# Neighbour sums begin with zeros written on chip; x comes in tile by tile with the attention

**Trace summary.** The page is one execution under the profiler, slowest core; times in us unless marked ns, Lnnn a source line. Parts: engine busy times, 40 slices in busy tenths (PEclk is TensorE's granted clock), DMA queues, the critical chain, the costliest instruction groups (busy, mean ns, idle before and its releaser), DMA issues. The chain is left out here.

```text
span 4720.3 us, 53006 instructions
## 1 busy us (share of the span) xinstructions
PE 3948.2 (84%) x12283; PEld 1920.8 (41%) x12284; DVE 2336.8 (50%) x5086; ACT 626.4 (13%) x1106; POOL 2713.0 (57%) x2908
## 2 busy tenths in 40 slices
PE   4878878787878558989899999989799994888886
PEld 2124444444444323333333333333355552666665
DVE  7874434343444215555555555555444447655554
ACT  5001111111111000000000000000011111244443
POOL 0667777777777416777777777777100003355654
PEclk7569989898989779999999999999899997999999
DMA  0011111111111157777777777777211112366665
GB/s 17 5 55 46 37 46 37 46 37 46 37 46 37 33 182 208 215 216 216 212 215 214 216 216 212 216 214 216 95 60 62 56 56 116 64 112 113 114 112 94
DMA packets 261991, 536.53 MB, mean 114 GB/s; under 512 B 75143, under 2 KB 112775, under 8 KB 259566
## 3 DMA queue, kind: packets, MB, share of 16 engines
q0 software_dynamic: 166912, 409.24, 33.6%
q1 hardware_dynamic: 94958, 126.12, 7.8%
HBM read 430.06 MB, written 105.11 MB: 113 GB/s over the span
## 5 line engine op out<-in xcount | busy, mean ns | idle before, releaser
L871 POOL DMA_INDIRECT rows<-h_dram,idx x1216 | 1164.3, 958 | 437.0 <-issue 291.9
L955 PE MATMUL sums<-rows,onehot 128*128 128x512 f32 x2432 | 1215.4, 620 | 189.3 <-DMA rows<-h_dram,idx 134.4
L548 POOL DMA_INDIRECT recs_dram<-ring_r,ring_i x960 | 932.9, 972 | 308.9 <-issue 282.9
L955 PEld LDWEIGHTS sums<-rows,onehot 128*128 128x128 f32 x2432 | 406.3, 189 | 987.9 <-DMA rows<-h_dram,idx 447.8
L906 DVE TENSOR_TENSOR y<-y,sums 128x512 f32 x608 | 417.2, 686 | 683.1 <-PE sums L955 672.7
L888 DVE TENSOR_SCALAR onehot<-iota_f,dw 128x128 f32<-128x128 f32 x1226 | 370.0, 356 | 0.0
L1039 POOL TENSOR_TENSOR rstd<-mv,half 128x4 f32<-128x4 f32 x16 | 16.1, 1009 | 524.5 <-DVE mv L1060 524.5
L1468 POOL DMA_INDIRECT out<-w,idx_r x136 | 216.8, 1594 | 153.6 <-DMA out<-w,idx_r 130.0
L1046 ACT ACTIVATE pr<-logit 128x32 f32<-128x32 f32 x16 | 3.7, 229 | 2058.9 <-DVE logit L1090 2058.9
L1172 PE MATMUL up<-tT,w 128*128 128x512 f32 x512 | 253.1, 658 | 0.0
L1184 PE MATMUL down<-mix,hT 128*128 128x512 f32 x512 | 231.5, 596 | 5.9 <-ACT hT L1051 5.9
(11 more groups left out here) (290 smaller groups left out, 5028.4 us busy)
## 6 DMA issues: line engine op xcount, KB each, us to landing
rows<-h_dram,idx POOLq DMA_INDIRECT x1216, 3.7
xin<-in_x SPq DMA_DIRECT2D x17, 1024.0 KB, 7.2
qT_sb<-qT_dram SPq DMA_DIRECT2D x65, 256.0 KB, 4.2
qT_dram<-qT SPq DMA_DIRECT2D x16, 1024.0 KB, 5.2
h_dram<-h_sb POOLq DMA_DIRECT2D x16, 1024.0 KB, 4.8
y<-in_x SPq DMA_DIRECT2D x8, 2048.0 KB, 22.8
yn_dram<-dst_w SPq DMA_DIRECT2D x64, 256.0 KB, 2.1
out<-y SPq DMA_DIRECT2D x16, 1024.0 KB, 4.3
```

What stands on the lines that cost most here:

```text
L548: pool.indirect_dma_start(out=A["recs"][:, :], out_offset=bass.IndirectOffsetOnAxis(ap=ring_i[:, h, c:c + 1], axis=0), in_=ring_r[:, h, c, ...
L871: pool.indirect_dma_start(out=rows[:, slot, :], out_offset=None, in_=A["h"][:, :], in_offset=bass.IndirectOffsetOnAxis(ap=idx[:, u, c:c + ...
L955: ins = nc.tensor.matmul(sums[:, bank(s), :], onehot[:, bank(s), h, :], rows[:, slot, :], start=(h == 0), stop=(h == 1))
```

**Starting point.**

| what | us |
|---|---|
| median of 3 runs | 4725.27 |
| lowest, highest | 4721.82, 4730.25 |
| the profiled execution, its own time | 4721.92 |
| its span in the trace | 4720.3 |
| busy in it: TensorE, GpSimd, VectorE, ScalarE | 3948.2, 2713.0, 2336.8, 626.4 |
| `nodes_stage` in it | about 1713 to 3327 |

**Task.**

```python
xn = layernorm(x)
# neighbour sums: h = xn @ W_gnn.T ; out[dst] += edge_weight * h[src]
# linear attention: softmax(q) @ (softmax(elu(k)+1).T @ v) @ w_proj + b_proj
x = x + gnn(xn, src, dst, edge_weight) + mix(xn)
x = x + ffn(layernorm(x))            # 2 shared experts, top 2 of 8 routed experts
```

**Patch.** The 8 loads of x into `y` are gone. VectorE writes zeros to the second half of `y` with memsets (8 of 128 x 2048), ScalarE to the first half with multiplications by 0 (8 of the same size), and the two halves gate VectorE's first addition. x comes in as one 256 KB DMA per tile, into a buffer of two tiles, issued right behind that tile's `qT`; it counts on the same semaphore, so TensorE's attention matmuls also wait for it. VectorE adds x, in place of the bias, to the attention. The bias, divided by 8, is added to each row of `mix`, in place of the copy of `mix` from PSUM: a row of the softmax of q sums to 1 per head, so over 8 heads this adds the whole bias.

```diff
 context_stage:
+                sp.dma_start(bias[:, :], A["b_proj"].rearrange("(o d) -> o d", o=1).broadcast_to([P, D])).then_inc(S["n_bias"], 16)
                 sp.dma_start(w_p[:, :, :], A["w_proj"]...
...
+                dve.wait_ge(S["n_bias"], 16)
+                nc.vector.tensor_scalar(part[:, :], bias[:, :], 1.0 / HEADS, None, ALU.mult).then_inc(S["c_dve"], 1)
+                dve.wait_ge(S["c_dve"], 3 + 3 * K)
                 for j in range(K):
                     dve.wait_ge(S["c_mm"], j + 1)
-                    nc.vector.tensor_copy(T.mix[:, j, :], m_ps[:, j, :]).then_inc(S["c_dve"], 1)
+                    nc.vector.tensor_tensor(T.mix[:, j, :], m_ps[:, j, :], part[:, :], ALU.add).then_inc(S["c_dve"], 1)
 nodes_stage, sync:
                     sp.dma_start(qT[:, a % 2, :, :], qt[blk, a, :, :, :]...).then_inc(S["n_xt"][a % 2], 16)
+                    sp.dma_start(xs[:, a % 2, :], x4[blk, :, a, :].rearrange("o p d -> p (o d)")).then_inc(S["n_xt"][a % 2], 16)
...
                 load_qt(slice(0, 1), 0)
-                sp.dma_start(bias[:, :], A["b_proj"]...
-                for c in range(8):
-                    w = TILES // 8
-                    sp.dma_start(y[:, c * w:(c + 1) * w, :], x3[:, c * w:(c + 1) * w, :]).then_inc(S["n_x"], 16)
...
                         sp.wait_ge(S["o_done"], it * BLK + a)
+                        sp.wait_ge(S["o_sb"], it * BLK + a)
 nodes_stage, vector:
-                dve.wait_ge(S["n_bias"], 16)
-                dve.wait_ge(S["n_x"], 16 * 8)
+                for c in range(8, 16):
+                    w = TILES // 16
+                    nc.vector.memset(y[:, c * w:(c + 1) * w, :], 0.0).then_inc(S["n_zero"], 1)
+                dve.wait_ge(S["n_zero"], 16)
...
-                                nc.vector.tensor_tensor(att[:, :], bias[:, :], o_ps[:, :], ALU.add).then_inc(S["o_sb"], 1)
+                                dve.wait_ge(S["n_xt"][i], n * 32 + 32)
+                                nc.vector.tensor_tensor(att[:, :], xs[:, i, :], o_ps[:, :], ALU.add).then_inc(S["o_sb"], 1)
 nodes_stage, scalar (new):
+                for c in range(8):
+                    w = TILES // 16
+                    nc.scalar.mul(y[:, c * w:(c + 1) * w, :]..., T.iota_f[:, :].unsqueeze(1).broadcast_to([P, w * K, P]), 0.0).then_inc(S["n_zero"], 1)
 nodes_stage, tensor:
-                                pe.wait_ge(S["n_xt"][i], n * 16 + 16)
+                                pe.wait_ge(S["n_xt"][i], n * 32 + 32)
```

More of the change, by code:

```diff
@@ L768, in context_stage @@
         inv = sb("inv", [P, K])
+        bias = sb("bias_c", [P, D])
+        part = sb("bias_8", [P, D])
         ctxT = sb("ctxT", [P, K, P])
@@ L814, in nodes_stage @@
         att = sb("att", [P, D])
-        bias = sb("bias", [P, D])
+        xs = sb("xs", [P, 2, D])
         idx = sb("idx", [P, 2, CHUNKS], I32)
@@ L839, in load_qt @@
                     sp.dma_start(qT[:, a % 2, :, :], qt[blk, a, :, :, :].rearrange("o p k t -> p (o k) t")).then_inc(S["n_xt"][a % 2], 16)
+                    sp.dma_start(xs[:, a % 2, :], x4[blk, :, a, :].rearrange("o p d -> p (o d)")).then_inc(S["n_xt"][a % 2], 16)
+                x4 = A["x"].rearrange("(b a p) d -> b p a d", a=BLK, p=P)
                 load_qt(slice(0, 1), 0)
-                sp.dma_start(bias[:, :], A["b_proj"].rearrange("(o d) -> o d", o=1).broadcast_to([P, D])).then_inc(S["n_bias"], 16)
-                x3 = A["x"].rearrange("(t p) d -> p t d", p=P)
-                for c in range(8):
-                    w = TILES // 8
-                    sp.dma_start(y[:, c * w:(c + 1) * w, :], x3[:, c * w:(c + 1) * w, :]).then_inc(S["n_x"], 16)
                 for it in turns(sp, TILES // BLK):
@@ L854, in _ @@
                             load_qt(bass.ds((it + 1) % BLOCKS, 1), 0)
-                sp.wait_ge(S["n_xt"][0], 16 * (TILES // 2 + 1))
+                sp.wait_ge(S["n_xt"][0], 32 * (TILES // 2 + 1))
             @block.gpsimd
@@ L926, in _ @@
                                 nc.vector.tensor_tensor(yn, yn, att[:, :], ALU.add).then_inc(S["n_y"], 1)
+            @block.scalar
+            def _(act):
+                for c in range(8):
+                    w = TILES // 16
+                    nc.scalar.mul(y[:, c * w:(c + 1) * w, :].rearrange("p t d -> p (t d)").rearrange("p (r c) -> p r c", c=P),
+                                  T.iota_f[:, :].unsqueeze(1).broadcast_to([P, w * K, P]), 0.0).then_inc(S["n_zero"], 1)
             @block.tensor
@@ L1653, in gps_layer @@
                      "c_load c_dve c_tr c_mm "
-                     "n_bias n_x n_idx n_dw n_y hot agg_done q_done q_red q_sub q_exp qn_done  o_done o_sb "
+                     "n_bias n_zero n_idx n_dw n_y hot agg_done q_done q_red q_sub q_exp qn_done  o_done o_sb "
                      "r_cnt r_cld r_part r_ast r_rank r_cps r_raw r_tr r_trfree r_hot r_tot r_start r_carry r_bound r_bfree r_rps r_place d_load d_dv1 d_dv2 d_pe d_pick d_tab d_tfree ring "
```

**Predicted.** The prediction took GpSimd's issue of gathers to bound the changed stage. Its terms, 43 us saved at the start and 2 us lost to the bias and x's loads, gave 4725 - 43 + 2 = 4684 us, range 4675 to 4702.

**Outcome.** Change in run time: -0.48%.

| | us |
|---|---|
| before, median of 6 runs | 4721.36 (4719.95 to 4730.25) |
| changed, median of 6 runs | 4699.71 (4697.77 to 4703.58) |
| ratio | 0.9952, 95% interval 0.9941 to 0.9963 |
| profiled execution of the changed kernel: its own time, its span | 4697.77, 4696.2 |

The kernel is 21.7 us faster. The forecast was 4684 us, 4675 to 4702: the time lies inside the range, but the gain is only a little over half of the 41 us that it summed up.

What follows compares the result with a forecast made beforehand.

Steps and rivals of the forecast that it cites:

- What sets the pace: In the changed stage, GpSimd's issue of 1216 gathers is the bound, so the stage's end moves by about 43 us.
- The price of the zeros: At the stage's start, VectorE's memsets at most 15.5 us, ScalarE's half about 17; first addition 43 us sooner.
- The earlier stop of 3.88 us: At the stage's start, GpSimd's stop for the first sums, while x's loads occupy the DMA engines; expected mostly to go.
- The price of the bias ahead of the projection's weights: Bias load ahead of the projection's weights: about 1 us lost.
- The price of x's loads amid the gathers: In the gather stage, some microseconds lost if x's 64 loads delay gathers, most of it absorbed.
- the ring: Between GpSimd's gathers and TensorE: with TensorE it should absorb most of the some microseconds of gather delay; when full, GpSimd stops.
- strongest rival: Amid the gathers, each x load runs the ring dry and stops GpSimd: 1.3 us each, 83 us, about 4766; slower 0.05.

**Why the prediction had the right direction and twice the gain.**

**What sets the pace: held.** The forecast took GpSimd's issue of gathers for the bound of the stage. With zeros in place of x, and no x at all, the time from the first gather to the last fell from 1605.9 us to 1565.0, and the kernel from 4727.05 to 4684.98: what GpSimd no longer stood at the start (40.4 us in one wait) went through to the end of the kernel. That is 42.1 us, where the forecast had 43.

**The price of the zeros: held.** It was put at about 17 us, so that VectorE would start 43 us sooner. The 8 memsets ran from 1724.59 to 1741.33, 16.7 us, ScalarE's half took 14.5 us, and VectorE entered its loop 20.1 us into the stage and not 63.3: 43.2 us sooner. The earlier stop of 3.88 us for the first sums went too.

**The price of the bias ahead of the projection's weights: held.** Forecast about 1 us. With the bias left out the kernel took 4699.41 us, and with it 4700.95: 1.5 us, a difference that the spread of the runs does not separate from nothing.

**The price of x's loads amid the gathers: mis-sized, and this is the main cause of the outcome.** The forecast said that these 64 loads would cost some microseconds, since "TensorE and the ring should absorb most of that", and its sum gave the loads and the bias 2 us together. Putting the loads in, on top of the zeros, moved the kernel from 4684.98 to 4699.41 us: 14.4 us, 0.23 us for each load of 256 KB. In single traces the time from the first gather to the last grew by 8.8 to 19.0 us, so the whole kernel's medians are the better measure. It is mostly the bytes that cost: with the loads cut to 16 of 512 columns, number and waits unchanged, the kernel took 4688.52 us, 37.9 less than the kernel before beside it, where the changed kernel, on another chip, took 4700.95, 26.1 less than the one beside it. A kernel with full loads issued at other moments, run beside the narrow one, took 4702.99, which is 14.5 us more. So the change takes the load of x off the start (42.1 us) and gives a third of that back later, in a stage that has no time to spare. The forecast named as its strongest rival that each load holds GpSimd up, at 1.3 us each; that came about at a sixth of the price. The measured time fell inside the range, near its upper end, only because the range reached 18 us above the sum. In the first comparison the gain was 21.7 us and in the second 26.1; the terms measured in the second add up to it (42.1 - 14.4 - 1.5 = 26.2), and the 4.4 us between the two comparisons are not explained.

Why little was absorbed can be read from the windows of the stage. Without x GpSimd issues 240 gathers in 300 us, one every 1.25 us, which is its own pace with hardly a wait: it has no slack. TensorE is shown busy for 270 to 274 us of 300, but that overstates it: at the pace that it shows back to back (18 matmuls in 7.89 us) its 565 matmuls would take some 248 us, an estimate, so it can catch up, but not at once. Where the trace shows it step by step, TensorE stands 1.09 us for a gather that lands late; the attention's 3.6 us of matmuls follow, and GpSimd reaches the full ring before TensorE has caught up. What GpSimd waits there it does not get back. That this is how all of the 14 us arise is argued from such places and not shown.

**A mechanism that was tried and fell.** In the changed kernel `qT` and x leave together; TensorE then idles, its clock falls for a few microseconds, and GpSimd waits 0.80 to 2.15 us fifteen times. The waits on the sums are 20 us longer than without x (94.6 and 74.5), which looked like the whole loss. It was one trace: another of the same kernel has 80.4 us of such waits, and one without the bias 75.8, while the medians of the kernels lie within 2 us of each other. With x issued some 4 to 8 or 19 to 21 us behind `qT` the clock stayed at 1.00 and no wait on the sums passed 1.0 us, but the kernel took 4702.99 us, no less. There the slowest gather landed 5.6 us after its issue, against 5.3 without x and 6.3 to 7.3 with `qT` and x together, while 36 gathers took GpSimd over 1.15 us to issue and not 0.95, each beside an issue of `qT`. How the loss is spread over GpSimd's waits and its gathers depends on where x's loads stand; in both places tried it is about 14 us. What exactly a transfer of x does to the gathers in flight, and why GpSimd's own instruction took 1.20 us in place of 0.95 in these places, stays open.

The Trainium skill, DMA: Bandwidth & Descriptors, section Queues, rings and completion order, says that each DMA engine takes turns between the queues that have work, a packet at a time. No run here shows the turns; late gathers behind a load of x from another queue fit it.

**What the first pair of traces seemed to say.** Some 9 us of the shortfall looked like slower DMA issues on GpSimd all through the program (957 ns and not 953 for each of 1216 gathers, 962 and not 958 for each of 960 scatters). The changed kernel run again had 953 and 958, so it is no property of the change, and its time was the same within the spread: 4700.95 and 4699.71 us.

**What to carry to other kernels.**

A transfer moved from an idle start into a busy loop is not free there just because the DMA engines are only three quarters busy: ask how much slack the loop's slowest engine has, not how much the average shows. Where the engine that sets the pace has no slack, what makes it stand stays in the kernel's time, even if the engines around it have some: 0.23 us for every 256 KB here. It was still worth it: the load cost 42 us where everything waited for it, and 14 us spread out.

**What the runs showed of the hardware that was not expected.**

- One program shows two speeds of GpSimd's DMA issue, 0.4% apart, over a whole execution: medians of 953 and 957 ns for the same gathers. All four traces taken on one chip had 953, the two on another 957, so it may go with the chip. A difference of a few us in such a stage between two single traces may be that.
- After TensorE had stood 0.98 and 0.86 us for two late gathers, its granted clock fell from 1.00, which is 2.4 GHz, to a mean of 0.69 over a slice of 5 us, so that part of the slice was at 1.2 GHz: ten matmuls took 6.26 us there, and the eight of the attention behind them 3.60.
- VectorE's memsets of 128 x 2048 are shown as 1.76 us each, but start 2.14 us apart, the gap being labelled issue. The Trainium skill, VectorE: DVE Perf Modes, section Zero memsets can be issued as uint32 (trn2), gives a memset one cycle for each element of a row. The trace agrees if the gap is counted in: 2.14 us for 2048 is 1.04 ns each, one cycle at the 0.96 GHz of the same page.
